# Post-norms read from PSUM, Softplus gates, a scan for the carried state, and row maxima taken in pairs

## The diff under test

- Post-norms (all four layers): the statistics are taken straight from PSUM, where ScalarE copied the result to SBUF before (g and m) or VectorE added a bias (s). The mean is subtracted while GpSimd works on the root. Then one instruction per tile scales and adds to x, where there were four scalings and one addition. In layer s the output bias is put into PSUM by four small products. Layer c has the same last two steps.
- Gates of layer g: Softplus in place of Abs, Exp, Ln, a minimum and a subtraction.
- State of layer g: ScalarE copies the additions out of PSUM, three scans replace 12 dependent multiply-adds, one copy and three multiplications per group. U has a last chunk more.
- Layer s: the scores of step a go to two neighbouring banks, and one maximum instruction reads both (64 of 1,024 columns in place of 128 of 512).
- Row loads of layer s: k is stored in its repeated form, each half comes in 4 loads of 256 KB in place of 8 of 128 KB.
- Two products of zeros, whose result nobody reads, before `g0.y`.
- New orders in all five lists (only the line with the zero products is shown).

```diff
--- before.py
+++ after.py
...
+        g1.L1@0 g1.st1@1 g0.ont@7 x0.fill0@2 g0.y@0 m0.set@7 g1.pt0@6 g1.pt1@2 g1.B0@4 g1.B1@0 g1.o0@3 m0.xt@2 g1.o1@6
...
+def ln_center(dve, bufs, out, source):
+
+    for j in range(TILES):
+        ins = dve.tensor_scalar(out(j), source(j), bufs.meanvar[:, j, 0:1], None, ALU.subtract)
+    return ins
+
+
+def ln_scale_add(dve, c, g, bufs, source):
+
+    for j in range(TILES):
+        ins = dve.scalar_tensor_tensor(out=tile_of(c, g, j), in0=source(j), scalar=bufs.rstd[:, j:j + 1], in1=tile_of(c, g, j),
+                                       op0=ALU.mult, op1=ALU.add)
+    return ins
...
+        dve.memset(c.nothing[:, :], 0.0).then_inc(c.nothing_set, 1)
...
+        if name == "fill":
+            unread = c.banks.claim(pe, "x", name, n, g, c.nothing_set, 1)
+            pe.wait_ge(c.nothing_set, 1)
+            zeros = c.nothing[:, :].unsqueeze(1).broadcast_to([P, TILES, P])
+            for _ in range(2):
+                pe.matmul(unread, c.nothing[:, :], zeros, start=True, stop=True)
+            return
...
-        if name == "y":
-            act.wait_ge(down_done, CHUNKS * (g + 1))
-            wait_past(act, x_done, g, 1, 0)
-            act.copy(y[:, :, :].rearrange("p j d -> p (j d)"), c.banks.at("m", "dn", 0, g)).then_inc(y_ready, 1)
...
         if name == "no":
-            dve.wait_ge(y_ready, g + 1)
-            ln_stats(dve, c, lambda j: y[:, j, :], post, link).then_inc(post_var, 1)
+            dve.wait_ge(down_done, CHUNKS * (g + 1))
+            summed = c.banks.at("m", "dn", 0, g).rearrange("p (j d) -> p j d", j=TILES)
+            ln_stats(dve, c, lambda j: summed[:, j, :], post, link).then_inc(post_var, 1)
+            ln_center(dve, post, lambda j: y[:, j, :], lambda j: summed[:, j, :]).then_inc(y_ready, 1)
         if name == "ao":
             dve.wait_ge(post_rstd, g + 1)
-            link(ln_scale(dve, post, lambda j: y[:, j, :], lambda j: y[:, j, :]))
-            dve.tensor_tensor(group_of(c, g), group_of(c, g), y[:, :, :], ALU.add).then_inc(x_done, 1)
+            dve.wait_ge(y_ready, g + 1)
+            ln_scale_add(dve, c, g, post, lambda j: y[:, j, :]).then_inc(x_done, 1)
 
...
         if name == "sp":
-            for i, part in enumerate(("q", "k")):
-                sp.wait_ge(taken[part], g + 1)
-                sp.dma_start(parts_dram[g, i].rearrange("a c t -> c a t"), parts[:, i, :, :].bitcast(F32)).then_inc(parts_stored, 16)
+            sp.wait_ge((upper, taken)[n]["q"], g + 1)
+            sp.dma_start(q_dram[g, :, :, n].rearrange("e d p t -> (e d) p t"),
+                         parts[:, 0, n, :].bitcast(F32)).then_inc(parts_stored, 16)
+            sp.wait_ge((upper, taken)[n]["k"], g + 1)
+            for a in range(PARTS):
+                sp.dma_start(k_dram[g, :, :, a, n].rearrange("e d p t -> (e d) p t"),
+                             parts[:, 1, n, :].bitcast(F32)).then_inc(parts_stored, 16)
         if name == "lr":
 
...
-                    sp.dma_start(q_rows[slot][rows, :, :].bitcast(F32).rearrange("r p t -> r (p t)"),
-                                 q_src[e, :, a, pairs].unsqueeze(1).broadcast_to(of_part)).then_inc(rows_loaded[slot], 16)
-                    sp.dma_start(k_rows[slot][rows, :, :].bitcast(F32).rearrange("r p t -> r (p t)"),
-                                 k_src[e, :, :, pairs]).then_inc(rows_loaded[slot], 16)
+                rows = slice(e * PAIR, e * PAIR + PRODUCTS)
+                q_from = q_dram[g, e].rearrange("d a p t -> (d a) (p t)")[:, of_half]
+                sp.dma_start(q_rows[slot][rows, :, :].bitcast(F32).rearrange("r p t -> r (p t)"),
+                             q_from.unsqueeze(1).broadcast_to([PARTS * DH, PARTS, HALF_PAIRS * SEQ])).then_inc(rows_loaded[slot], 16)
+            for e in range(2):
+                rows = slice(e * PAIR, e * PAIR + PRODUCTS)
+                k_from = k_dram[g, e].rearrange("d a b p t -> (d a b) (p t)")[:, of_half]
+                sp.dma_start(k_rows[slot][rows, :, :].bitcast(F32).rearrange("r p t -> r (p t)"),
+                             k_from).then_inc(rows_loaded[slot], 16)
...
         if name == "a":
 
-            pair, j, e = n // (2 * TILES), n % (2 * TILES) // 2, n % 2
+            pair, j = n // TILES, n % TILES
             half = 2 * g + pair // HALF_PAIRS
-            if pair % HALF_PAIRS == 0 and j == 0 and e == 0:
-                pe.wait_ge(rows_loaded[half % SLOTS], 16 * 4 * PARTS * (half // SLOTS + 1))
-            rows = slice(e * PAIR, e * PAIR + ZEROS_END)
-            pe.matmul(claim(), q_rows[half % SLOTS][rows, pair % HALF_PAIRS, j * P:(j + 1) * P],
-                      k_rows[half % SLOTS][rows, pair % HALF_PAIRS, :], start=True, stop=True).then_inc(filled[name], 1)
+            if pair % HALF_PAIRS == 0 and j == 0:
+                pe.wait_ge(rows_loaded[half % SLOTS], 16 * 2 * PARTS * (half // SLOTS + 1))
+            ps = claim(pair=True)
+            for e in range(2):
+                rows = slice(e * PAIR, e * PAIR + ZEROS_END)
+                mm = pe.matmul(ps[:, e, :], q_rows[half % SLOTS][rows, pair % HALF_PAIRS, j * P:(j + 1) * P],
+                               k_rows[half % SLOTS][rows, pair % HALF_PAIRS, :], start=True, stop=True)
+            mm.then_inc(filled[name], 1)
         if name == "mx":
 
-            pe.wait_ge(taken["a"], A_N * g + QUAD_ROWS * (n + 1))
-            pe.transpose(claim()[0:QUAD_ROWS, 0:P], maxima[:, g % 2, QUAD_ROWS * n:QUAD_ROWS * (n + 1)], c.ident[:, :]).then_inc(filled[name], 1)
+            pe.wait_ge(taken["a"], A_N * g + QUAD_STEPS * (n + 1))
+            pe.transpose(claim()[0:QUAD_ROWS, 0:P], maxima[:, g % 2, n].rearrange("p e r -> p (e r)"), c.ident[:, :])\
+              .then_inc(filled[name], 1)
         if name == "b":
 
...
         if name == "y":
+            pe.wait_ge(rows_set, 1)
+            ps = claim()
+            one = slice(PRODUCTS, PRODUCTS + 1)
+            for j in range(TILES):
+                pe.matmul(ps[:, j * P:(j + 1) * P], k_rows[0][one, 0, 0:P].bitcast(F32), bias_o[one, :],
+                          start=(j == 0), stop=False, skip_group_check=True)
             pe.wait_ge(taken["at"], g + 1)
-            ps = claim()
-            for j in range(TILES):
-                mm = pe.matmul(ps[:, j * P:(j + 1) * P], attn_t[:, j * P:(j + 1) * P], w_o[:, :], start=True, stop=True)
+            for j in range(TILES):
+                mm = pe.matmul(ps[:, j * P:(j + 1) * P], attn_t[:, j * P:(j + 1) * P], w_o[:, :],
+                               start=False, stop=(j == TILES - 1), skip_group_check=True)
...
             dve.wait_ge(filled["a"], A_N * g + n + 1)
-            column = n // QUAD_ROWS * QUAD_ROWS + n % 2 * 2 * TILES + n % QUAD_ROWS // 2
-            dve.tensor_reduce(maxima[:, g % 2, column:column + 1], c.banks.at("s", "a", n, g), AX.X, ALU.max)\
+            dve.tensor_reduce(maxima[:, g % 2, n // QUAD_STEPS, :, n % QUAD_STEPS], c.banks.pair_at("s", "a", n, g), AX.X, ALU.max)\
                .then_inc(taken["a"], 1)
...
             dve.wait_ge(filled["y"], g + 1)
             dve.wait_ge(filled["xt"], G)
-            dve.tensor_tensor(y[:, :, :], c.banks.at("s", "y", 0, g).rearrange("p (j d) -> p j d", j=TILES),
-                              bias_o[:, :].unsqueeze(1).broadcast_to([P, TILES, D]), ALU.add).then_inc(taken["y"], 1)
-            dve.wait_ge(taken["y"], g + 1)
-            ln_stats(dve, c, lambda j: y[:, j, :], post, link).then_inc(post_var, 1)
+            attended = c.banks.at("s", "y", 0, g).rearrange("p (j d) -> p j d", j=TILES)
+            ln_stats(dve, c, lambda j: attended[:, j, :], post, link).then_inc(post_var, 1)
+            ln_center(dve, post, lambda j: y[:, j, :], lambda j: attended[:, j, :]).then_inc(taken["y"], 1)
         if name == "ao":
             dve.wait_ge(post_rstd, g + 1)
-            link(ln_scale(dve, post, lambda j: y[:, j, :], lambda j: y[:, j, :]))
-            dve.tensor_tensor(group_of(c, g), group_of(c, g), y[:, :, :], ALU.add).then_inc(x_done, 1)
+            dve.wait_ge(taken["y"], g + 1)
+            ln_scale_add(dve, c, g, post, lambda j: y[:, j, :]).then_inc(x_done, 1)
 
...
             act.wait_ge(filled["vf"], 2 * g + n + 1)
             act.activation(kv[g % 2][:, tiles, 1, :], both[:, :, 0:D], ACT.Copy, scale=-1.0)
-            wait_past(act, exp_z_done, g, 2, n)
-            act.activation(abs_z[:, :, :], both[:, :, D:D + SLOTS], ACT.Abs).then_inc(abs_done, 1)
-            act.wait_ge(abs_done, 2 * g + n + 1)
-            wait_past(act, write_ready, g, 2, 0)
-            act.activation(gate[:, tiles, :], abs_z[:, :, :], ACT.Exp, scale=-1.0).then_inc(exp_z_done, 1)
-        if name == "ln":
-            act.wait_ge(exp_z_done, 2 * g + 2)
-            act.activation(gate[:, :, :], gate[:, :, :], ACT.Ln, bias=1.0).then_inc(log_done, 1)
+            wait_past(act, filled["G"], g, 2, 0)
+            wait_past(act, filled["D"], g, 1, 0)
```

(113 more changed lines are left out.)

197 lines of the change are left out of this document (94 added, 103 removed).

## The computation

```python
# layer g: gated slot attention, 4 heads, 64 slots, head size 32
f = log_sigmoid((x @ Wf).reshape(b, t, H, M)) / 8.0
s = 1.0 - exp(f)
# each step of the recurrence over t:
hk = hk * exp(f_t)[:, :, None, :] + k_t[..., :, None] * s_t[..., None, :]
p = softmax(einsum('bhk,bhkm->bhm', q_t * scale, hk))
hv = hv * exp(f_t)[..., :, None] + s_t[..., :, None] * v_t[..., None, :]
o_t = einsum('bhm,bhmv->bhv', p, hv)
# layer m: 8 experts of 176 (2 chosen for each token) and a shared one
h = silu((x @ w1 + b1) * (x @ w3 + b3)); y = h @ w2 + b2
# layer s: softmax attention, 16 heads of size 8, biases on qkv and on the output
out = softmax(q @ k.T / sqrt(8)) @ v; out = out @ W_out + b_out
# layer c: channel mixing, r = sigmoid(xr @ Wr), out = r * (relu(xk @ Wk)**2 @ Wv)
```

## The kernel as it stood

| what | before |
|---|---|
| time, median of 3 runs (lowest to highest) | 318.39 us (316.25 to 319.22) |
| the profiled execution: its time, and the span of its slowest core | 319.4 us, 317.7 us |
| granted TensorE clock, the two dies | 0.915 and 0.926 of full speed |
| busy over the span of 317.7 us: TensorE, VectorE, ScalarE, GpSimd | 265.6, 235.9, 158.7, 56.3 us |
| busy in 0 to 80 us (mostly layer g): TensorE, VectorE, ScalarE | 62.5, 55.7, 38.0 us |
| busy in 80 to 168 us (mostly layer m) | 82.3, 59.5, 38.8 us |
| busy in 195 to 288 us (layer s) | 86.8, 76.3, 62.8 us |
| busy in 288 to 317.7 us (end of s, layer c) | 11.6, 18.3, 8.1 us |

### One profiled run, no edit

How to read it: one execution, slowest core, us unless ns; L and a number is a source line. 1 busy time by engine, 2 the same in 40 slices (tenths; PEclk the granted TensorE clock), 3 DMA queues, 4 the chain that set the end, 5 groups by cost and what they waited for, 6 DMA issues and landing times.

```text
span 317.7 us, 5497 instructions; the slowest of 8 cores (313.6 to 317.7 us)
## 1 busy us (share of the span) xinstructions
PE 265.6 (84%) x2014; PEld 148.0 (47%) x2014; DVE 235.9 (74%) x620; ACT 158.7 (50%) x226; POOL 56.3 (18%) x52
## 2 busy tenths in 40 slices
PE   5568799987599999987999967889999999997270
PEld 1235568866254765633664643332433434434250
DVE  4626878689568577785659989897997998655664
ACT  1279773143067156343533165273775768994140
POOL 2760000121501010159940011000000000110211
PEclk9989987599799799997999985997998999999956
DMA  5306520000000000000554000333041000000011
GB/s 121 86 7 119 124 79 3 2 2 3 0 2 0 2 0 1 0 1 2 171 117 110 1 5 0 121 79 74 4 102 38 6 0 4 6 2 0 1 34 33
DMA packets 14471, 11.63 MB, mean 37 GB/s; under 512 B 5086, under 2 KB 12849, under 8 KB 13932
## 3 DMA queue, kind: packets, MB, share of 16 engines
q1 hardware_dynamic: 14444, 11.28, 14.4%
HBM read 8.43 MB, written 2.75 MB: 35 GB/s over the span
## 4 chain that ended last, share of the span: by engine, by line
PE 64%; DVE 20%; ACT 5%; issue 4%; SPq 3%; POOL 1%; DMA 1%; DVEq 0%; POOLq 0%; ACTq 0%
PE psum L666 15%; DVE sa_maxima L1066 8%; PE psum L686 8%; PE psum L1002 8%; PE psum L988 5%; PE psum L972 5%; PE psum L674 2%; SPq L359 2%; ACT sa_probs L930 2%; DVE sa_xn L219 1%; PE psum L1407 1%; PE psum L1339 1%; PE psum L955 1%; PE psum L1347 1%; PE psum L1417 1%
## 5 line engine op out<-in xcount | busy, mean ns | idle before, releaser
L1066 DVE TENSOR_REDUCE sa_maxima<-psum 128x1 f32<-128x512 f32 x128 | 79.4, 679 | 6.7 <-PE psum L972 6.5
L930 ACT ACTIVATE sa_probs<-psum 128x1024 f32<-128x1024 f32 x64 | 62.1, 1026 | 20.1 <-PE psum L988 19.8
L666 PE MATMUL psum<-me_xn_t,weights_up 128*128 128x512 f32 (+1 forms) x104 | 52.6, 638 | 0.7 <-ACT me_xn_t L610 0.7
L988 PE MATMUL psum<-sa_q_rows,sa_k_rows 64*128 64x512 f32 x128 | 31.0, 487 | 9.6 <-DVE sa_maxima L1066 5.0
L1002 PE MATMUL psum<-sa_probs,sa_v_one 128*32 128x512 f32 x256 | 34.0, 640 | 0.1
L622 ACT ACTIVATE me_first<-psum,weights_up_bias 128x512 f32<-128x512 f32 (+1 forms) x26 | 17.6, 685 | 31.5 <-PE psum L666 26.6
L972 PE MATMUL psum<-sa_k_rows,sa_q_rows 62*128 62x512 f32 x128 | 32.9, 472 | 0.5 <-DVE sa_maxima L1066 0.2
L666 PEld LDWEIGHTS psum<-me_xn_t,weights_up 128*128 128x128 f32 (+1 forms) x104 | 18.6, 197 | 19.9 <-issue 15.8
L686 PEld LDWEIGHTS psum<-weights_down,me_hidden 128*128 128x128 f32 (+1 forms) x208 | 25.7, 197 | 4.6 <-issue 3.6
L753 DVE SCALAR_TENSOR_TENSOR me_both<-psum,weights_up_bias,me_first 128x512 f32<-128x512 f32 (+1 forms) x26 | 20.0, 781 | 9.8 <-PE psum L666 4.6
L988 PEld LDWEIGHTS psum<-sa_q_rows,sa_k_rows 64*128 64x128 f32 x128 | 13.3, 192 | 29.4 <-ACT sa_probs L930 10.3
(11 more groups left out here) (248 smaller groups left out, 401.7 us busy)
## 6 DMA issues: line engine op xcount, KB each, us to landing
parts_scratch<-sa_parts SPq DMA_DIRECT2D x4, 512.0 KB, 3.1
sa_q_rows<-parts_scratch SPq DMA_DIRECT2D x16, 128.0 KB
sa_k_rows<-parts_scratch SPq DMA_DIRECT2D x16, 128.0 KB
weights_up<-in_L_ffn_w SPq DMA_DIRECT2D x2, 704.0 KB
weights_down<-in_L_ffn_w SPq DMA_DIRECT2D x1, 704.0 KB
x_res<-in_L_attn_x SPq DMA_DIRECT2D x2, 256.0 KB, 4.3
out<-x_res SPq DMA_DIRECT2D x2, 256.0 KB, 2.3
sa_q_rows<-max_scratch SPq DMA_DIRECT2D x16, 8.0 KB
```

Of the source, the lines that this page charges most:

```text
L666: pe.matmul(ps[0:size[n], :], up[k][:, n * P:n * P + size[n]], xn_t[:, g % 2, :], start=True, stop=True)\
L930: act.activation(probs[:, unit % UNITS, n % 2 * 2:n % 2 * 2 + 2, n % 4 // 2, :], c.banks.pair_at("s", "b", n, g), ACT.Exp)\
L988: mm = pe.matmul(ps[:, e, :], k_rows[half % SLOTS][rows, pair % HALF_PAIRS, kb * P:(kb + 1) * P], q_rows[half % SLOTS][rows, pair % HALF_P ...
L1066: dve.tensor_reduce(maxima[:, g % 2, column:column + 1], c.banks.at("s", "a", n, g), AX.X, ALU.max)\
```

## Timing with the edit

Change in run time: +2.1%.

| what | before | after |
|---|---|---|
| time, median of 4 runs (lowest to highest) | 318.81 us (316.25 to 319.65) | 326.19 us (325.31 to 341.18) |
| ratio after to before, 95% interval | | 1.0212 [1.0171, 1.0254] |
| span of the slowest core of the profiled execution | 317.7 us | 323.6 us |

The change makes the kernel 2.1% slower.

The account below looks back on a forecast made before the run. Layer g was taken as bound by chained waits, layer m by TensorE, layer s by VectorE's maxima with TensorE nearly full; 5 + 4 + 2 = 11 us, from 318.4 to about 307.5 us, range 301 to 316 us.

Parts of the forecast that it names:

- 4 us of gain for layer s: Layer s: paired maxima save VectorE 5 us; with TensorE also busy for 86.8 of 93 us, 4 us are counted.
- The first figure: Layer s, VectorE: 64 paired maxima of 1.15 us cost 74 us in place of 79.4, 5 us less.
- the next one: Layer s: of the 5 us saved on VectorE, 4 us count, as TensorE is also busy for 86.8 of 93 us.
- The rival in the prediction: Layer s: needing two free banks costs TensorE 0.3 us per pair, 19 us, ending near 326 us; slower by over 1%: 0.07.
- Layers g and m: Layer g gives 5 us by less dependent work; layer m, bound by TensorE whose work stays, gives nothing.
- layer g's shorter chains: Layer g: gates with Softplus alone give 2.5 us, group 0's state about 3 us; 5 us in all.
- The state's step: Layer g, group 0: a copy and a 512-element scan, some 1.5 us, replace 3.01 us of steps and 1.81 us of multiplications.
- about 3 were counted: Layer g, group 0's state: the copy and scan before the next product are worth about 3 us.
- The tail: Behind layer s, no engine full: bias addition (0.69 us) and additions to x (0.69 us, also layer c) go; 2 us.

## Review

### Why the prediction was wrong

**The main cause.** The prediction counted 4 us of gain for layer s and put nothing on the new order of its steps. The kernel got slower because, in that new order with its new assignment of PSUM banks, the stretch from the first transpose of layer s to its last exponential took 149.3 us in place of 139.3. With layers s and c put back, together with the order from the end of group 0's layer m on, and all of the new layers g and m kept, the kernel took 317.1 us against 326.2, and the stretch 139.7 us. That the order does it, and not the new instructions, is seen on two kernels that both have the new row loads and unpaired maxima: in the old order the kernel took 318.1 us, with a stretch of 138.7 us and TensorE idle for 10.0 us of it, in the new order 324.8 us, with 147.6 and 18.9 us. In the changed kernel TensorE stood idle for 18.7 us of the stretch in place of 10.9, 5.0 us of the difference at DMAs (6.7 in place of 1.7 us), and its busy time there was 2.2 us longer, at a mean granted clock of 0.91 in place of 0.93.

**What in the order it is, as far as shown.** It asks for the rows and for the maxima's return as early as they can come, and one queue carries both. With the old way of loading rows in the new order the kernel took 338.0 us; in the old order the two ways of loading differ by 1 us. But no single wait was the cause. With the maxima ahead of the row loads the kernel took 325.2 us and the wait moved to the row loads. With the first scores placed later it took 328.7 us and the wait moved to banks that VectorE still held. The Trainium skill says in "TensorE: Matmul & The Clock Gate", section "Step-by-step: what each phase is for", that matmuls stay in program order. The trace agrees: TensorE stood 3.18 us at the first paired score with the products of layer m that stood behind it not started. Which moves cost most is open, and so is how much is the sequence and how much the banks: with banks assigned anew by one simple rule and unpaired maxima, the old sequence took 325.4 us and the new one 326.7.

**The paired maxima: 5 us of VectorE's time, 4 us counted.** The first figure was right: 64 maxima of 1,219 ns are busy 75.1 us, where 128 of 679 ns were busy 79.4. The step that failed is the next one, that four fifths of it would shorten layer s. With the pair taken apart in the new order the kernel took 324.8 us against 326.2, the same within the intervals, since VectorE's saved time turned into waiting (20.1 us before the maxima with the pair, 17.3 us apart, 6.7 us in the kernel before). The rival in the prediction named the pair of banks as the danger, priced it at 0.3 us for each of 64 pairs and came to 326 us, near what was measured. But in the new order the time is as long with single scores in freely assigned banks (326.7 us), so that its number was met by another mechanism, the order. A loss with the pair is seen only in the old order of layer s, where with banks assigned anew the paired kernel took 334.0 us or more and the unpaired one 325.4; most other steps of layer s also have other banks in these two kernels, so the pair's own price is not shown.

**Layers g and m: 5 us and nothing forecast, 3.8 us in all measured, and not where forecast.** The prediction gave layer g 5 us by shorter chains, and layer m nothing, since TensorE's work there stays. With the new g and m alone the kernel gained 0.9% (317.1 us). But the first up-projection of layer m, with the same steps of layer g ahead of it in both kernels, began at 83.45 us in place of 83.33 (the median of the eight cores: 81.9 in place of 80.4), so layer g had given nothing. From there to the first transpose of layer s the kernel before and the changed one show these windows (length, then busy us and instructions of TensorE, its weight loads, VectorE, ScalarE and GpSimd, then granted clock, DMA share, GB/s):

```profile
83.30:146.10 62.80, 59.79 (x248) 34.73 (x249) 44.70 (x142) 28.05 (x45) 14.03 (x10) 0.93 0.00 1
```

```profile
83.40:142.30 58.90, 56.97 (x251) 32.31 (x248) 45.28 (x147) 28.23 (x45) 10.23 (x8) 0.98 0.00 1
```

The whole gain arose here: 2.8 us by TensorE's busy time, at a granted clock of 0.98 in place of 0.93, and 1.1 us by less idle time (1.9 in place of 3.0 us). Over the eight cores the stretch took 57.8 to 59.5 us in place of 62.6 to 63.3. So TensorE's work stayed but for one up-projection fewer and three small routing steps more of group 1, as forecast, but its time did not stay: the kernel before had a granted clock of 0.50 from 83.3 to 86 us and of 0.70 and 0.88 from 102 to 106 and 106 to 110 us, the changed one 1.00 from 86 us on. No run has the new layer g without the new layer m, so which of their changes did it is open.

**Why layer g's shorter chains gave nothing.** The gates' logarithms of group 0 were complete at 21.25 us in place of 23.90, but the products `g0.G0` that read them began at 26.88 us in place of 26.84, behind the transposes of k in TensorE's order. The state's step was mis-sized. The prediction put a copy and a scan at 1.5 us; the copy takes 0.59 us and each scan of 512 elements 1.22 us, and there are three for each group. From the copy to the next product it took group 0 35.89 - 33.99 = 1.9 us in place of 36.80 - 32.74 = 4.1, which is 2.2 us where about 3 were counted. The Trainium skill says in "DVE: opcode table, instruction layouts, handler registers and perf-mode slots", section "6. Datapath and trigger behaviour", that the built-in scan runs at half throughput. The trace agrees: 1.22 us, where the other operations of 512 elements take 0.69 us. Two of these scans also stood ahead of what group 1's products waited for, as the timeline of the changed kernel shows:

```profile
65.22 2.44 DVE L1570 TENSOR_TENSOR_SCAN gs_state_v<-gs_adds,gs_decay 64x512 f32<-64x512 f32 x2
...
71.55 0.68 DVE L1616 TENSOR_TENSOR gs_p_keep<-gs_logit,gs_keep 128x512 f32<-128x512 f32 x1
...
72.29 2.31 PE L1454 MATMUL psum<-ident,gs_p_keep 128*128 128x128 f32 x8 [6.31 <-DVE gs_p_keep L1616]
```

VectorE took group 1's two v scans (2.44 us) and group 0's post-norm first, and the `gs_p_keep` product of group 1 only at 71.55 us. TensorE stood 6.31 us, its longest wait in the trace. Two windows behind it (columns as above):

```profile
72.00:76.00 4.00, 3.63 (x64) 2.90 (x68) 3.62 (x15) 1.25 (x3) 0.43 (x1) 0.50 0.02 4
76.00:84.00 8.00, 8.00 (x117) 7.07 (x111) 4.15 (x13) 0.59 (x1) 2.21 (x2) 0.50 0.01 2
```

TensorE came back at a granted clock of 0.50, 1.2 GHz, and kept it for some 12 us of work, where the kernel before had 1.00 and 0.94 in the windows 70 to 76 and 76 to 84 us. So x of group 0 was written by 71.6 us in place of 78.1, and yet the first up-projection of layer m began no earlier.

**The tail: 2 us forecast, 0.3 measured.** The bias addition and the additions to x went as foreseen. From the end of the output products of layer s to the statistics of layer c it took 303.15 - 299.26 = 3.9 us in place of 297.86 - 292.55 = 5.3. But the order, the bias products and a lower clock took it back, in the timeline of the changed kernel:

```profile
296.08 1.15 PE L1045 MATMUL psum<-weights_bias_out,sa_k_rows 1*128 1x128 f32 x8
...
297.17 2.08 PE L1049 MATMUL psum<-weights_w_out,sa_attn_t 128*128 128x128 f32 x8
...
315.79 1.13 DVE L224 SCALAR_TENSOR_TENSOR x_res<-cm_y,cm_post_rstd,x_res 128x128 f32<-128x128 f32 x4
316.84 0.87 DVE L197 BATCH_NORM_STATS2 cm_post_stats<-cm_y 128x6 f32<-128x128 f32 x4
```

The bias products run on TensorE from 296.08, behind the attention's transpose in TensorE's order, though they need nothing computed in this layer. The output products, whose input was copied by 296.78, begin at 297.17, and then take 2.08 us in place of 1.16 (granted clock 0.75 from 295 to 299.3 us, in place of 1.00 from 290 to 293 us before): the two together took 3.1 us from the transpose's end (296.16) to their own (299.26), in place of 1.8. At the end, group 0's last scaling (1.13 us at 315.79) stands in front of group 1's statistics; in the kernel before it was done by 307.4 us, ahead of all that.

**The rest of layer m.** The second half of layer m, that of group 1, is interleaved with layer s and shared its fate: its last hidden values came at 185.8 us in place of 182.3, 3.5 us later, after a lead of 3.8 us at the first transpose of layer s.

### What to carry to other kernels

A hand-made order of steps, and the banks that go with it, are a part of the kernel with a price of their own. When a change brings new operations and new orders together, measure them apart: here the new layers g and m gained 3 us and the new order of layer s lost 9 or more. A saving on an engine counts only if another engine can feed it faster; ask for each saved us which wait will take it. Unchanged work is not unchanged time: up to layer s, layer m did nearly the same products in 3.9 us less. Here an order that left a transfer no slack made TensorE wait once and then run slower for a while, and removing one such wait only uncovered the next.

### What the runs showed that was not expected

- The same new stores and loads are worth 12 us (338.0 against 326.2 us) in one order and nothing (0.993 against 0.991 of before) in another.
- The maxima's exchange through DRAM took 1.5 us from the issue of the store to the issue of the load when alone and 5.5 us behind 1 MB of row loads on the same queue.
- A scan of 512 elements took 1,225 ns with 128 partitions and 1,192 to 1,221 ns with 64.
- Assigning the PSUM banks anew in an otherwise unchanged order moved the time from 317.1 to 325.4 us, nearly as much as the whole loss in layer s: banks are to be held fixed when something else is measured.
- In layer m the kernel before had a granted clock of 0.70 from 102 to 106 us, though TensorE was busy for 4.00 of these 4 us and for 3.92 of the 4 us ahead of them.
